# The experts' down product, transposed and 512 wide, from rounded parts and rests

## The diff under test

The down weights are split like the gate-up weights (13 more units of two chunks each, in the first batch's causal stage, spread over 15 heads). The down product has the weights as the stationary side and the tokens as the moving side: for each half of the 256 columns, rounded weights times rounded hidden, weight rests times rounded hidden, and rounded weights times hidden rests, six matmuls of 512. ScalarE rounds the hidden tile; GpSimd (beside the search) or VectorE (alone) subtracts for the rest. The sum stands transposed; ScalarE copies it to SBUF and TensorE turns it back with eight transposes before VectorE adds it. Alone, the last chunk keeps the old form in banks of its own. The split down weights lie in the tile of the first head's weights, whose load waits until the down products are done.

```diff
+UNITS = DOWN_FROM + -(-CH // 2)
 def down(self, pe, n):
-    pe.wait_ge(m.hidden_ready, b * CH + (n + 3))
-    for t in range(TB):
-        last = pe.matmul(self.ps[4 + t // 2][:, (t % 2) * D:(t % 2 + 1) * D], self.hidden[:, n % 2, t * P:(t + 1) * P],
-                         self.wd[:, n % BUFS, :], ...)
+    pe.wait_ge(m.hidden_hi_ready, b * CH + (n + 1))
+    terms = [(c, w, self.hidden_hi) for c in range(DC) for w in range(2)] + [(c, 0, self.hidden_lo) for c in range(DC)]
+    for i, (c, w, hidden) in enumerate(terms):
+        if i == 2 * DC:
+            pe.wait_ge(m.hidden_lo_ready, b * CH + (n + 1))
+        last = pe.matmul(self.ps[4 + c][:, :], self.wd[:, n % 2, w, c * P:(c + 1) * P], hidden[:, n % 2, :], ...)
+    last.then_inc(m.down_done, 1)
+def turn_back(self, pe, ident, bank):
+    for c in range(DC):
+        pe.wait_ge(m.yT_saved, b * DC + (c + 1))
+        if c == 0 and self.lag == 1:
+            pe.wait_ge(m.yT_saved, b * DC + DC)
+        for t in range(TB):
+            last = pe.transpose(self.ps[bank + t // 2][:, ...], self.yT[:, c, t * P:(t + 1) * P], ident[:, :])
+    last.then_inc(m.y_done, 1)
+def save_yT(self, act):
+    act.wait_ge(m.down_done, b * CH + self.chunks)
+    for c in range(DC):
+        act.activation(self.yT[:, c, :], self.ps[4 + c][:, :], ACT.Copy).then_inc(m.yT_saved, 1)
+def round_hidden(self, act, n):
+    act.wait_ge(m.hidden_ready, b * CH + (n + 3))
+    act.activation(self.hidden_hi[:, n % 2, :], self.act_g[:, n % 2, :], ACT.Copy).then_inc(m.hidden_hi_ready, 1)
+def rest_hidden(self, engine, n):
+    engine.wait_ge(m.hidden_hi_ready, b * CH + (n + 1))
+    engine.tensor_tensor(self.hidden_lo[:, n % 2, :], self.act_g[:, n % 2, :], self.hidden_hi[:, n % 2, :].bitcast(F32), ALU.subtract) \
+          .then_inc(m.hidden_lo_ready, 1)
 # sync: the first head's weights are loaded later, down weights after the down product that frees their half
-        load_first(sp, m, b + 1)
+            n = k + 2 - self.lag
+            if 2 <= n < self.chunks:
+                sp.wait_ge(m.down_done, b * CH + (n - 1))
+                self.load_d(sp, n)
         load_early(sp, m, b + 1)
+            sp.wait_ge(m.down_done, b * CH + CH)
+        load_first(sp, m, b + 1)
 # result: waits for y_done
-        dve.wait_ge(m.down_done, b + 1)
+        dve.wait_ge(m.y_done, b + 1)
 # alone, TensorE
-                if n:
-                    x.down(pe, n - 1)
+                if n > 1:
+                    x.down(pe, n - 2)
-            x.down(pe, CH - 1)
+            x.down(pe, CH - 2)
+            x.last_down(pe)
+            x.turn_back(pe, consts[0], 2)
 # alone, ScalarE and VectorE
+                if n > 0:
+                    x.round_hidden(act, n - 1)
+                if n > 0:
+                    x.rest_hidden(dve, n - 1)
 # beside the search, GpSimd (one of its turns)
+                    rest(at - 1)
+                    chunk(at)
                     sweep(pair, 1, s, 0)
                     sweep(pair, 1, s, 1)
+                        rest(at)
+                        chunk(at + 1)
 # beside the search, ScalarE
                         sweep(pair, 1, s, 1)
+                        rounded(at)
 # beside the search, TensorE: down products moved back
-                        down(at + 1)
                         up(at + 2)
+                        down(at + 1)
                         scores(other[1], coming, 0)
                         up(at + 3)
-                        down(at + 2)
                         scores(other[1], coming, 1)
+                        down(at + 2)
 # end of a stage beside the search
-            project(t3, BACK)
+            project(t3, BACK[:2])
+            if beside:
+                experts.turn_back(pe, ident, 4)
+            project(t3, BACK[2:])
 # first batch's causal stage
-            return range(min(GU_FROM + 2 * h, UNITS), min(GU_FROM + 2 * h + 2, UNITS))
+            first = lambda k: GU_FROM + -(-(UNITS - GU_FROM) * k // SPLIT_HEADS)
+            return range(first(h), first(h + 1)) if h < SPLIT_HEADS else range(0)
```

More of the change, by code:

```diff
@@ L48 @@
 GU_FROM = V_FROM + H // GROUP * DC
-UNITS = GU_FROM + CH
+DOWN_FROM = GU_FROM + CH
+UNITS = DOWN_FROM + -(-CH // 2)
+SPLIT_HEADS = H - 1
 HALF_LOADS = H // 2
@@ L52 @@
 LOADS = tuple(len(range(k, CH, BUFS)) for k in range(BUFS))
+DOWN_LOADS = tuple(len(range(k, CH, 2)) for k in range(2))
 def pieces(n):
@@ L326, in shared @@
     m.tT = tile("tT", [P, DC, S])
-    m.cwT = tile("cwT", [E, S])
     m.xn, m.hT, m.first_w = tile("xn", [P, TB, D]), tile("hT", [P, DC, S]), tile("first_w", [P, 2, 2, DC, HD], F32R)
+    m.cwT = m.xn[0:E, 0:2, :].rearrange("p t d -> p (t d)")
     m.bn, m.mv = tile("bn_x", [P, TB, 6]), tile("mv_x", [P, TB, 2])
@@ L368, in shared @@
     m.gu_done, m.silu_done, m.weighted_ready, m.hidden_ready = sem("gu_done"), sem("silu_done"), sem("weighted_ready"), sem("hidden_ready")
+    m.hidden_hi_ready, m.hidden_lo_ready, m.yT_saved, m.y_done = sem("hidden_hi_ready"), sem("hidden_lo_ready"), sem("yT_saved"), sem("y_done")
+    m.wd_last_in, m.last_down_done, m.y_begun = sem("wd_last_in"), sem("last_down_done"), sem("y_begun")
     m.down_done, m.result_ready, m.out_stored = sem("down_done"), sem("result_ready"), sem("out_stored")
@@ L523, in __init__ @@
         self.wgu = m.w_parts
-        self.wd = tile(f"wd_{self.lag}_{b}", [P, BUFS, D])
+        self.wd = m.first_w[:, :, :, :, :].rearrange("p k s c n -> p k s (c n)")
+        self.chunks = CH if self.lag == 1 else CH - 1
+        self.wd_last = tile(f"wd_last_{b}", [P, D]) if self.lag == 2 else None
         self.cwB = tile(f"cwB_{self.lag}_{b}", [P, BUFS, S])
         self.act_g = tile(f"act_g_{self.lag}_{b}", [P, 2, S])
-        self.hidden = tile(f"hidden_{self.lag}_{b}", [P, 2, S])
+        self.yT = self.act_g if self.lag == 1 else tile(f"yT_{b}", [P, DC, S])
+        self.hidden_hi, self.hidden_lo = (tile(f"{n}_{self.lag}_{b}", [P, 2, S], F32R) for n in ("hidden_hi", "hidden_lo"))
     def load_weights(self, sp, n):
@@ L537, in load_d @@
     def load_d(self, sp, n):
-        sp.dma_start(self.wd[:, n % BUFS, :], self.io["wd"][n]).then_inc(self.m.wd_in[n % BUFS], 16)
+        at = n % 2 * D
+        sp.dma_start(self.wd[:, n % 2, :, :].bitcast(F32), self.m.halves[DOWN_FROM + n // 2].rearrange("p (s n) -> p s n", s=2)[:, :, at:at + D]) \
+          .then_inc(self.m.wd_in[n % 2], 16)
     def sync(self, sp, router):
@@ L542, in sync @@
         router.load_gate(sp)
-        load_first(sp, m, b + 1)
+        sp.wait_ge(m.qk_done, (b + 1) * (2 * H))
         for n in range(BUFS):
             self.load_gu(sp, n)
-            self.load_d(sp, n)
+            if n < 2:
+                self.load_d(sp, n)
+        if self.lag == 2:
+            sp.dma_start(self.wd_last[:, :], self.io["wd"][CH - 1]).then_inc(m.wd_last_in, 16)
         for k in range(CH):
@@ L550, in sync @@
                 self.load_gu(sp, k + BUFS)
-            if BUFS <= k + 1 < CH:
-                self.load_d(sp, k + 1)
             if k == 0:
@@ L560, in sync @@
                 self.load_weights(sp, k + 2)
+            n = k + 2 - self.lag
+            if 2 <= n < self.chunks:
+                sp.wait_ge(m.down_done, b * CH + (n - 1))
+                self.load_d(sp, n)
         load_early(sp, m, b + 1)
+        if b + 1 < B:
+            sp.wait_ge(m.down_done, b * CH + CH)
+        load_first(sp, m, b + 1)
         sp.wait_ge(m.result_ready, b * TB + TB)
@@ L591, in down @@
         m, b = self.m, self.b
-        pe.wait_ge(m.wd_in[n % BUFS], b * (16 * LOADS[n % BUFS]) + 16 * (n // BUFS + 1))
+        pe.wait_ge(m.wd_in[n % 2], b * (16 * DOWN_LOADS[n % 2]) + 16 * (n // 2 + 1))
+        pe.wait_ge(m.hidden_hi_ready, b * CH + (n + 1))
[3 more added lines that the diff above has]
+                pe.wait_ge(m.hidden_lo_ready, b * CH + (n + 1))
+            last = pe.matmul(self.ps[4 + c][:, :], self.wd[:, n % 2, w, c * P:(c + 1) * P], hidden[:, n % 2, :],
+                             start=(n == 0 and i % 2 == 0 and i < 2 * DC), stop=(n == self.chunks - 1 and i >= 2 * DC))
@@ L593, in down, with last_down @@
+        last.then_inc(m.down_done, 1)
+    def last_down(self, pe):
+        m, b, n = self.m, self.b, CH - 1
+        pe.wait_ge(m.wd_last_in, 16)
         pe.wait_ge(m.hidden_ready, b * CH + (n + 3))
         for t in range(TB):
-            last = pe.matmul(self.ps[4 + t // 2][:, (t % 2) * D:(t % 2 + 1) * D], self.hidden[:, n % 2, t * P:(t + 1) * P],
-                             self.wd[:, n % BUFS, :], start=(n == 0 and t % 2 == 0), stop=(n == CH - 1 and t % 2 == 1))
-        if n == CH - 1:
-            last.then_inc(m.down_done, 1)
+            last = pe.matmul(self.ps[t // 2][:, (t % 2) * D:(t % 2 + 1) * D], self.act_g[:, n % 2, t * P:(t + 1) * P],
+                             self.wd_last[:, :], start=(t % 2 == 0), stop=(t % 2 == 1))
+        last.then_inc(m.last_down_done, 1)
@@ new lines, in turn_back @@
+    def turn_back(self, pe, ident, bank):
```

(98 more changed lines are left out.)

## The program it belongs to

```python
# layer 1, for each batch: 8 heads against a memory of 256 rows, three steps
xi = heads(layernorm(layernorm(x)) @ Wq.T)
for _ in range(3):
    w = entmax15(einsum('bhsd,hnd->bhsn', xi, K) * beta)    # root search for tau
    xi = einsum('bhsn,hnd->bhsd', w, V)
x = x + xi @ Wo.T
# layer 2: causal attention of 16 heads, then experts
h = rmsnorm(layernorm(x) + attention) 
cw = top-6 weights of 16 experts
g, u = t @ eg_w, t @ eu_w                                    # 16 experts x 176 rows
routed = einsum('eti,edi,te->td', silu(g) * u, ed_w, cw)
shared = silu(t @ sg_w.T) * (t @ su_w.T) @ sd_w.T            # 352 rows
out = x + residual + routed + shared
```

## Where the time went without the edit

| what | value |
|---|---|
| median of 3 runs | 2007.68 us (2005.57 to 2008.66) |
| profiled execution | 2010.93 us, span 2009.0 us |
| TensorE busy | 1808.5 us (90%) |
| VectorE busy | 1353.7 us (67%) |
| ScalarE busy | 1024.1 us (51%) |
| GpSimd busy | 615.9 us (31%) |
| down product, L596, x800 | 190.3 us busy |
| gate-up product, L586, x800 with tT_hi and x400 with tT_lo | 290.8 and 159.8 us busy |
| SiLU, L604, x100 | 59.4 us busy, 594 ns each |
| routing weight, L569, x88 | 111.9 us busy, 1271 ns each |

### One profiled run, no edit

How to read it: one execution, slowest core, us unless ns; L and a number is a source line. 1 busy time by engine, 2 the same in 40 slices (tenths; PEclk the granted TensorE clock), 3 DMA queues, 4 the chain that set the end, 5 groups by cost and what they waited for, 6 DMA issues and landing times. The chain is left out here.

```text
span 2009.0 us, 26494 instructions
## 1 busy us (share of the span) xinstructions
PE 1808.5 (90%) x8514; PEld 1479.4 (74%) x8514; DVE 1353.7 (67%) x4187; ACT 1024.1 (51%) x2449; POOL 615.9 (31%) x1048
## 2 busy tenths in 40 slices
PE   7764589999899999999999999999999989999898
PEld 6553477778777777778777777777777777777787
DVE  5999975444999985443899985543899986453311
ACT  2666645552666654552577653553467753554111
POOL 0445515540344331220234431221243441222022
PEclk9898699999999999999999999999999999999899
DMA  4222217731223313220222233220232221420264
GB/s 134 79 79 94 79 63 258 254 133 51 83 92 99 104 61 115 74 74 27 88 93 92 92 98 103 76 74 11 67 121 92 92 84 54 145 75 22 94 211 150
DMA packets 87096, 195.26 MB, mean 97 GB/s; under 512 B 10352, under 2 KB 37744, under 8 KB 86960
## 3 DMA queue, kind: packets, MB, share of 16 engines
q1 hardware_dynamic: 84272, 191.47, 28.4%
q10 hardware_dynamic: 2688, 2.11, 0.3%
HBM read 165.62 MB, written 27.92 MB: 96 GB/s over the span
## 5 line engine op out<-in xcount | busy, mean ns | idle before, releaser
L586 PE MATMUL bank<-tT_hi,w_parts 128*128 128x512 f32 x800 | 290.8, 424 | 19.1 <-ACT act_g L604 10.2
L1286 DVE BATCH_NORM_STATS2 bn_True<-r_True 128x6 f32<-128x512 f32 x432 | 268.7, 691 | 2.3 <-ACT r_True L1134 2.3
L896 POOL TENSOR_SCALAR r_True<-R_True,tau_True 128x256 f32<-128x256 f32 x432 | 196.7, 475 | 170.9 <-DVE tau_True L1312 170.9
L1134 ACT ACTIVATE r_True<-R_True,neg_tau_True 128x256 f32<-128x256 f32 x432 | 179.4, 498 | 85.1 <-DVE tau_True L1312 85.1
L569 POOL TENSOR_TENSOR act_g<-act_g,cwB 128x512 f32<-128x512 f32 x88 | 111.9, 1271 | 353.0 <-ACT act_g L604 353.0
L1580 POOL TENSOR_SCALAR prob_of<-prob_of,rinv_of 128x128 f32<-128x128 f32 x192 | 100.4, 542 | 333.2 <-DVE rinv_of L1774 333.2
L951 PE MATMUL bank<-fold_G,wT_True 128*128 128x256 f32 x768 | 175.7, 382 | 26.5 <-ACT R_True L1124 18.1
L586 PEld LDWEIGHTS bank<-tT_hi,w_parts 128*128 128x128 f32 x800 | 154.5, 193 | 57.0 <-issue 12.1
L596 PE MATMUL bank<-wd,hidden 128*128 128x256 f32 x800 | 190.3, 382 | 1.2 <-DVE hidden L612 1.2
L1124 ACT ACTIVATE R_True<-bank,one_less_max_True 128x256 f32<-128x256 f32 x288 | 111.8, 471 | 155.8 <-DVE one_less_max_True L1266 155.8
L951 PEld LDWEIGHTS bank<-fold_G,wT_True 128*128 128x128 f32 x768 | 143.0, 190 | 52.0 <-issue 25.6
(11 more groups left out here) (264 smaller groups left out, 3826.2 us busy)
## 6 DMA issues: line engine op xcount, KB each, us to landing
w_parts<-halves SPq DMA_DIRECT2D x132, 512.0 KB, 3.4
first_w<-halves SPq DMA_DIRECT2D x32, 512.0 KB, 3.2
w_parts<-halves SPq DMA_DIRECT2D x16, 1024.0 KB, 5.8
halves<-parts_beside_first SPq DMA_DIRECT2D x25, 512.0 KB, 2.9
wd<-in_wd SPq DMA_DIRECT2D x100, 128.0 KB, 3.5
halves<-parts_False SPq DMA_DIRECT2D x24, 512.0 KB, 2.9
cwB<-cw_dram SPq DMA_DIRECT2D x32, 256.0 KB, 4.0
tT<-in_units SPq DMA_DIRECT2D x25, 256.0 KB, 3.6
```

Source lines behind the costliest of these rows:

```text
L586: last = pe.matmul(self.ps[bank[which]][:, :], self.wgu[:, n % BUFS, w, which, c, :], t[:, c, :], start=(i == 0), stop=(i == len(terms) - 1))
L896: last = pool.tensor_scalar(r[:, i, j, e, :], R[:, pair[i], j, e, :], BIG, tau[:, i, 2 * j + e:2 * j + e + 1], ALU.min, ALU.max)
L1134: last = act.activation(r[:, i, j, e, :], R[:, pair[i], j, e, :], ACT.Relu, bias=neg_tau[:, pair[i], 2 * j + e:2 * j + e + 1])
L1286: dve.bn_stats(bn[:, k % 2, i, j, :], r[:, i, j, :, :].rearrange("p e n -> p n e")).then_inc(m.stats_done, 1)
```

## Forecast, written ahead of the run

TensorE was taken to set the pace where the fourth batch's experts run alone, VectorE beside the search. The sum was 2007.7 - 7 (alone) - 3 (beside the search) + 1 (first causal stage), about 1999 us, range 1989 to 2011 us.

## Timing with the edit

Change in run time: +1.6%.

The changed kernel takes 2041.45 us (median of 4 runs, 2036.82 to 2043.48) against 2008.17 us (4 runs, 2005.57 to 2009.03): ratio 1.0164, 95% interval 1.015 to 1.0178. It is 33 us slower. The profiled execution of the changed kernel is the fastest of its four, 2036.82 us, and that of the kernel before took 2010.93 us, so the two traces show only 26 us of the 33 (spans 2035.0 and 2009.0 us).

The account below looks back on a forecast made before the run.

Parts of the forecast that it names:

- Beside the search: Three search stages with experts beside: TensorE's relief, GpSimd and ScalarE work fitting idle time, stage ends; together about -3 us.
- The relief of TensorE: Three stages beside the search: TensorE relieved of 9 us each, a quarter counted as VectorE is nearly full: -2.5 us each.
- The strongest rival of the forecast: Beside the search, down waits for rounding and rest; VectorE waits 1 us in 18 turns: about 2018 us; chance of slower 0.17.
- The first causal stage: First batch's causal stage: splitting 13 more weight units falls into GpSimd's idle time and costs about 1 us.
- The ends of the stages: End of each stage beside the search: sum copied, turned back and added before VectorE goes on, +1.5 us each.
- Alone: Fourth batch's experts running alone: 24 chunks save 8.8 us, against about 2.5 us for end transposes and wait; net about -7 us.
- The matmul term: Down product of experts alone: six 512-wide rounded matmuls take about 1.37 us, so each chunk saves 0.36 us.

## Review

### Why the prediction was wrong

**The main cause.** The change was forecast to take 2007.7 us down to 1999 us and made it 2041.45 us. Two pieces of added GpSimd work carry it. With the 75 subtractions beside the search left out (TensorE then waits for no rest either) the kernel took 2025.85 us (15.6 us less), with the 13 added weight splits left out 2028.59 us (12.9 us less), with neither 2006.64 us, level with 2008.47 us for the kernel before in the same comparison (ratio 0.9991, 0.9981 to 1.0001). All the rest of the change, matmuls of another form, roundings, another order and another end, came to nearly nothing in sum.

**Beside the search: forecast -3 us, measured +21.8 us.** The step that failed is that GpSimd's 25 subtractions of 1.3 us a stage fit into its idle time and so were priced at nothing. They do fit; but in that time VectorE was not idle, and GpSimd holds it up. In the changed kernel a VectorE step of 16 columns that reads two tensors lasted 1.31 us in place of 0.17 us, beginning 0.02 us after a GpSimd subtraction of 1.29 us and ending with it. A step of 16 columns that reads one tensor lasted 1.21 us. VectorE sets the pace there, so such a stretch is on the path: 10.6 us more of them in three searches, and 7.6 us more of waits, mostly for scores. With the subtraction replaced by two clamps of 0.48 us in the same place, the kernel took 2028.63 us, 12.8 of the 15.6 us.

The Trainium skill, "SBUF — State Buffer", section "SBUF: two separate sides", says that VectorE and GpSimd share a port pair that one of them holds for a whole instruction, whichever starts first. On VectorE's side it names instructions in a 2-port mode and, against a GpSimd instruction that reads SBUF, those with two SBUF inputs. By that rule, the trace agrees where GpSimd started first: 1.31 us behind 1.29 us. In which mode the step of one tensor ran, no trace shows. The sums of 512 columns, which read one tensor, took 0.69 us with or without such a GpSimd instruction beside them.

**The relief of TensorE: forecast a quarter of 9 us a stage, measured nothing.** VectorE is about 95% busy there, and how much of the saving reaches the end depends on what VectorE waits for; its gaps grew from 18.8 us to 26.4 us in three searches. Even with neither the subtractions nor the added splits the three searches took 691.1 us, against 688.4 us before. TensorE waits up to 1 us behind ScalarE's rounding of the hidden tile.

**The strongest rival of the forecast: 2018 us, as TensorE would reach the next scores late and VectorE wait 1 us for them in each of 18 turns.** Its direction was right, but this is the smaller part. VectorE's waits for scores rose by 9.3 us in the three searches. With one down product per middle turn put behind the scores, VectorE's gaps fell to 19.1 us and the kernel took 2046.7 us, 5 us more, since the stretched steps rose from 33.7 to 49.5 us. With the subtractions left out the gaps rose to 30.5 us and the kernel was 15.6 us faster.

**The first causal stage: forecast +1 us, measured +9.3 us in the trace.** The step that failed is that the 13 added splits fall into GpSimd's idle time. GpSimd also scales the probabilities that TensorE waits for, and its queue keeps its order. With 38 units and not 25, two or three a head, TensorE waited 10.4 us for scaled probabilities and not 2.0 us. The longest of these waits, 5.55 us, is not for a split's own 0.61 and 1.28 us: GpSimd stood idle 7.32 us for the load of a third unit, with the scaling queued behind it. Within TensorE's idle time its granted clock fell to 0.50, the lower level of 1.2 GHz, for 6.8 us. In the whole stage TensorE was idle 11.9 us where it had been idle 5.5 us, and busy 2.6 us longer for the same matmuls. GpSimd is busy 106 of 202 us there, so its share alone didn't warn; the order of its queue does, as far as the traces tell.

**The ends of the stages: forecast +4.5 us, measured +2.7 us** with the causal stages in it. This held in kind; the size was too high.

**Alone: forecast -7 us, measured -4.9 us.** The matmul term was right: 1.36 us for six rounded matmuls of 512 where the old product took 1.73 us. What the forecast left out is 2.5 us near the start of the stage, in which TensorE stood for a load of gate-up weights (5.02 us in the chain) and had not stood before. The end, from the last gate-up product on, took 1.9 us more. VectorE's subtraction of the rest, which reads two SBUF tensors, took 1.34 us on the mean and not 0.7 us: 21 of the 24 began beside GpSimd's routing product and took 1.42 to 1.43 us, the other three 0.69 us. Of those 21 only the last stands in the chain that ended last.

### What to carry to other kernels

Where VectorE sets the pace, an added GpSimd instruction is not free because GpSimd is idle: look, in the order of time, at which of VectorE's small steps it will run beside, those that read one tensor too, and count up to one whole GpSimd instruction for each. With shorter GpSimd instructions less was lost here; moving one moved the collision. A busy share hides this, as the stretched step counts as busy: compare the longest with the median duration of one line. And work put into the queue of an engine that serves the critical chain delays it by that work and by whatever the work itself waits for, a load here for which it stood 7.32 us, whatever the engine's average load.

### What the runs showed of the hardware

- A GpSimd product or subtraction of two 128x512 float32 tensors (1.27 to 1.29 us) stretched VectorE steps of 128x16 with two SBUF inputs from 0.17 us to as much as 1.31 us, and steps of 128x16 with one SBUF input to 1.21 us. A GpSimd clamp with one tensor (0.48 us) stretched such steps to 0.34 and 0.42 us. VectorE's sums over 512 columns of one tensor stayed at 0.69 us beside either, and its reciprocals of 128x16 at 0.25 us beside such a product or subtraction.
- Taking waits away from VectorE by another order of TensorE's work made the kernel 5 us slower: gaps 26.4 to 19.1 us, stretched steps 33.7 to 49.5 us.
- TensorE's granted clock stood at 0.50 (1.2 GHz) from 325.9 to 332.7 us, beginning in an idle time of 5.55 us; before that it had been busy. In the kernel before, without that idle time, it was 1.00 through the stage.
- Six rounded 512-wide matmuls took 1.36 us, against 1.73 us for four full float32 ones of 256 columns with the same contraction.
